# A graph layer on one core: transposed sums handed over in two halves, and seven more chunks with the short hand-over

## The chip, the core and the metric

The kernel runs on one core of a Trainium2 chip. The metric is the device time of one execution in microseconds. The median of 3 runs of the kernel before is 885.27 us (884.85 to 886.47).

## What is computed

```python
def ssp(t): return jax.nn.softplus(t) - LOG2
h = jnp.maximum(_layernorm(x), 0.0)            # x: 100000 x 128, float32
Wij = (ssp(edge_attr_20 @ W_f1 + b_f1) @ W_f2 + b_f2) * edge_weight[:, None]   # 25000 edges
x_ij = (h @ W_in2f)[dst] * Wij                 # gather one node row for each edge
agg = segment_sum(x_ij, src)                   # sum over edges with the same src (sorted by dst)
out = x + ssp(agg @ W_o1 + b_o1) @ W_o2 + b_o2
```

Only the rows that edges point at are normalised and multiplied by `W_in2f`. The product with `W_o1` is taken ahead of the sum into nodes, so that `agg` in memory already holds rows times `W_o1`, on top of a bias that it is cleared to.

## The kernel before

**Edge stage.** The 25000 edges are 49 chunks of 512, four tiles of 128 each (`CHUNKS`, `TPC`). GpSimd gathers the node rows of all 196 tiles first (L549), then scatters the messages (L563). In between, the other three engines run a loop over chunks. TensorE's `step(n)` (L786 on) does in this order: `sum_pairs(n-1)` (L754), which multiplies the messages of chunk n-1 by a matrix of equal sources, so that edges with one source inside a chunk are added up and come out transposed in the PSUM bank `ps_sumT`; `transpose_h(n)` (L740); `sum_rows(n-1)` (L765), the sums times `wo1`, four tiles with two instructions each; `sum_onward(n-1)` (L777), which carries sums of late tiles of the chunk before into this one; `in2f`, `filter_2` (L728, L725); `spread_last` (L783); and `filter_1` or, from chunk 20 on, `filter_1_rows` (L715, L721) for chunk n+1. ScalarE's `step(n)` does: log (L612), copy of the transposed sums to `sumT` (`evac_sumT`, L616), copy of the transposed h (L620), features (L589), copy of the finished rows into `rows_io` (L631), copy of g (L626), exp for chunk n+1 (L608), centring of chunk n+1 in four calls (L638). VectorE makes act1 (L1076), the matrices of equal sources (L1023), the messages (L1059), and `find_onward` (L1040).

**Why an add waits for an earlier add.** A scatter is an indirect DMA that adds rows to `agg`. Two of them in flight must not touch the same row, so each launch waits for the one `back` tiles before it (the wait in front of L563), and what could meet within that distance is added on the chip first. The distance is three tiles (`DISTANCE`) for chunks below `FAR_FROM`, which is 28, and four (`TPC`) from there on. With three, `sum_onward` needs three products (6 instructions at L777) and `find_onward` two comparisons; with four it needs six products (12 instructions) and three comparisons.

**SyncE's queue at the end of the edge stage** is one order written out by hand. Eight early loads of x go beside chunks 28 to 35. After the last features, 14 loads of x go into parts of `rows_io` whose messages have been scattered (`load_x_after`, L462 to L469; load of pair p waits until 2p+2 chunks are scattered, L466). Then SyncE waits for the sums of the last chunk (L475), issues five loads of x into `work_sb` and one, of pair 14, into `rows_io` (`plan_x`), waits in `low_final(0)` (L488) for 28 scattered chunks, and then issues the loads of `agg` (L460).

**Node stage.** 98 blocks of 1024 rows, each in two halves: load `agg` (7 slots), transpose on TensorE (L869), exp, log, min and max (L686, L691, L1231), times `wo2` (L728), add x (L1241), store (L484). Blocks 18, 41 and 66 (`LOWS`) may only be loaded when 35, 42 and all 49 chunks have been scattered. Loads of x go beside the stores (`x_beside`); with every fourth block a pair's load waits for its scatters: pair 15 with block 4, pair 16 with block 8, pair 17 with block 12, and so on to pair 23 with block 36.

Of the kernel before, what the change touches and what calls it, by code (L numbers as in the profile page):

```python
# [11 lines left out]
ACT = mybir.ActivationFunctionType  # L12
# [14 lines left out]
CHUNK = TPC * P  # L27
CHUNKS = -(-EDGES // CHUNK)
TILES = CHUNKS * TPC
GROUP = 7  # L30
# [17 lines left out]
ASLOTS = 7  # L48
NATURAL = 21
DISTANCE = 3  # L50
FAR_FROM = 4 * GROUP
PART = CHUNKS - NATURAL
PTILES = PART * TPC
LOWS = (18, 41, 66)
# [70 lines left out]
def gnn_layer(nc, x, src, dst, edge_attr, edge_weight, w_in2f, w_f1, b_f1, w_f2, b_f2, w_o1, b_o1, w_o2, b_o2, out):  # L125
# [4 lines left out]
    with ExitStack() as ctx:  # L130
# [7 lines left out]
        def sem(name):  # L138
            return ctx.enter_context(nc.semaphore(name))
# [33 lines left out]
        h, hT, g, soft1, sumT, act1, msg = (work_sb[:, k * CHUNK : (k + 1) * CHUNK] for k in range(7))  # L173
# [96 lines left out]
        ps_sumT = bank[6]  # L270
# [68 lines left out]
        sumT_sb = sem("sumT_sb")  # L339
# [186 lines left out]
        def _(gp):  # L526
# [27 lines left out]
            for t in range(TILES):  # L554
                chunk, j = divmod(t, TPC)
                if j == 0:
                    gp.wait_ge(msgs_ready, chunk + 1)
                    gp.wait_ge(rows_set, chunk + 1)
                back = TPC if chunk >= FAR_FROM else DISTANCE
                if t >= back:  # L560
# [17 lines left out]
        def _(act):  # L578
# [34 lines left out]

            def evac_sumT(n):
                act.wait_ge(paired, n + 1)
                act.activation(sumT[:, :], ps_sumT[:, :], ACT.Copy).then_inc(sumT_sb, 1)  # L616

            def evac_hT(n):
                act.wait_ge(hT_ps, n + 1)
# [21 lines left out]
            def step(n, first=False, ahead=2):  # L641
                log_1(n)
                if not first:
                    evac_sumT(n - 1)
                evac_hT(n)
                if ahead == 3:
                    cast_feats(n + 1)
                elif ahead >= 1:
                    evac_featT(n + 1)
                if ahead == 2:  # L650
                    copy_feats(n + 2)
                if not first:
                    evac_sum(n - 1)
                evac_g(n, first)
                if ahead >= 1:
                    exp_1(n + 1)
                    centre(n + 1)
# [18 lines left out]
            for n in range(NATURAL - 1, CHUNKS - 1):  # L676
                step(n, ahead=3)
            step(CHUNKS - 1, ahead=0)
            evac_sumT(CHUNKS - 1)
            evac_sum(CHUNKS - 1)  # L680

# [23 lines left out]
        def _(pe):  # L705
# [52 lines left out]
                mm.then_inc(paired, 1)  # L758

            def sum_rows(n, first=False):  # L760
                pe.wait_ge(sumT_sb, n + 1)
                if not first:
                    pe.wait_ge(msgs_ready, n)
                for j in range(TPC):
                    mm = pe.matmul(  # L765
                        ps_sum[:, j * D : (j + 1) * D], sumT[:, j * P : (j + 1) * P], wo1[:, :],
                        start=j == 0, stop=True, skip_group_check=True,
                    )
                if first:
                    mm.then_inc(sum_ps, 1)  # L770
# [15 lines left out]
            def step(n, first=False, second=False, ahead=True, moved=False, refilled=False, back=DISTANCE, back_next=DISTANCE):  # L786
                if not first:
                    sum_pairs(n - 1)
                transpose_h(n)
                if not first:  # L790
                    sum_rows(n - 1, first=second)
                if ahead and not moved:
                    transpose_feats(n + 1)
                if not first and not second:
                    sum_onward(n - 1, back)
                in2f(n, first)
                filter_2(n, first)
                if refilled:
                    pe.wait_ge(cols_set, 1)
                if not first:  # L800
                    spread_last(n, back_next)
                if ahead and moved:
                    filter_1_rows(n + 1)
                elif ahead:
                    filter_1(n + 1)
# [43 lines left out]
            with pe.Fori(3, NATURAL - 1) as n:  # L849
                step(n)  # L850
            with pe.Fori(NATURAL - 1, FAR_FROM) as n:
                step(n, moved=True)
            step(FAR_FROM, moved=True, back_next=TPC)
            with pe.Fori(FAR_FROM + 1, CHUNKS - 1) as n:
                step(n, moved=True, back=TPC, back_next=TPC)
            step(CHUNKS - 1, ahead=False, back=TPC, back_next=TPC)
            sum_pairs(CHUNKS - 1)
            sum_rows(CHUNKS - 1)
            sum_onward(CHUNKS - 1, TPC)

# [37 lines left out]
        def _(dve):  # L898
# [173 lines left out]
            def step(n, c, group, first=False, final=False, back=DISTANCE):  # L1072
                if not final:
                    lead(c, group)
                dve.wait_ge(log1, n + 1)
                dve.scalar_tensor_tensor(act1[:, :], soft1[:, :], LOG_CAP, ps_a1[:, :], ALU.min, ALU.max).then_inc(act1_sb, 1)  # L1076
                find_pairs(n, c, group, first)
                messages(n, c)
                if not first:
                    find_onward(n - 1, c, back)  # L1080
                if not final and c == GROUP - 1:
                    dve.wait_ge(msg_sb, TPC * (n + 1))
                    enter_group(group + 1)
# [86 lines left out]
            def set_moved():  # L1170
                dve.wait_ge(vals_ps, 1)
                cols = [ps_last[:, r * PTILES : (r + 1) * PTILES] for r in range(3)]
                own(dve.tensor_copy(dst_idx[:, moved], cols[0]))
                own(dve.tensor_copy(src_cols[:, 0, moved], cols[1]))
                own(dve.tensor_copy(weight[:, moved], cols[2]))
                own(dve.tensor_tensor(
                    by_chunk(src_cols[:, 1, moved]), by_chunk(src_cols[:, 0, moved]),
                    dump_row_1[:, :].rearrange("p (a j) -> p a j", a=1).to_broadcast([P, PART, TPC]), ALU.subtract,
                ))
                dve.nop().then_inc(cols_set, 1)  # L1180
# [24 lines left out]
            for c in range(GROUP):  # L1205
# [3 lines left out]
                elif c == 1:  # L1209
                    set_moved()  # L1210
            with dve.Fori(1, FAR_FROM // GROUP) as group:
                for c in range(GROUP):
                    step(group * GROUP + c, c, group)
            with dve.Fori(FAR_FROM // GROUP, GROUPS - 1) as group:
                for c in range(GROUP):
# [58 lines left out]
```

## Time and profile before

| what | value |
|---|---|
| median of 3 runs | 885.27 us |
| the profiled execution, own time | 886.41 us |
| its span | 884.3 us |
| TensorE busy | 723.9 us, 82% |
| VectorE busy | 635.3 us, 72% |
| GpSimd busy | 603.1 us, 68% |
| ScalarE busy | 532.4 us, 60% |
| DMA | 252.66 MB, mean 286 GB/s |

The profile is of one execution; its span is the time between the first and the last instruction, and 2.1 us lie around it. PE is TensorE's matmuls, PEld its weight loads, DVE VectorE, ACT ScalarE, POOL GpSimd, SPq the DMA queue of SyncE. A row of a timeline gives start, duration, engine, line, operation, tiles, count, and in brackets the idle time before it with the one who ended it.

### The profile page before, as it was taken

The numbers are of one execution on the slowest core, as the hardware profiler recorded it, in microseconds if no ns is written. First come the engines' busy times: TensorE is split into PE (matmuls) and PEld (weight loads), VectorE is DVE, ScalarE is ACT, GpSimd is POOL, SyncE is SP. The second block draws the span as 40 slices with busy tenths as digits, with TensorE's granted clock in tenths as the row PEclk, the third lists the DMA queues.
The fourth block names the chain that finished last, engine by engine and source line by source line (L and its number), as shares of the span: only waits on it lengthen the run. The fifth ranks groups of instructions, "written<-read, shape, count | busy, mean of one in ns | idle before, by whom it ended". The sixth has DMA issues, their size and how long they took to land.

```text
span 884.3 us, 17079 instructions
## 1 busy us (share of the span) xinstructions
PE 723.9 (82%) x5190; PEld 624.7 (71%) x5190; DVE 635.3 (72%) x2048; ACT 532.4 (60%) x988; POOL 603.1 (68%) x450
## 2 busy tenths in 40 slices
PE   1475599999999999999999489729776899699885
PEld 1133578877877777777777379629775898599885
DVE  8897677778778787787666358418665588669785
ACT  2444366566666665656566167518665688579784
POOL 7877777777777778888867877777736354646530
PEclk9998799999999999999999889969999899989998
DMA  6799899997256666555595699999999999999998
GB/s 169 245 362 355 308 399 410 408 406 290 65 113 124 130 129 105 72 77 79 68 309 105 161 332 365 358 357 361 359 375 419 353 418 419 418 418 419 420 419 329
DMA packets 107651, 252.66 MB, mean 286 GB/s; under 512 B 23874, under 2 KB 54017, under 8 KB 101334
## 3 DMA queue, kind: packets, MB, share of 16 engines
q1 hardware_dynamic: 73110, 226.44, 67.4%
q0 software_dynamic: 34496, 25.72, 18.8%
q8 instruction: 16, 0.26, 0.1%
q14 instruction: 29, 0.24, 0.1%
HBM read 133.90 MB, written 118.20 MB: 285 GB/s over the span
## 4 chain that ended last, share of the span: by engine, by line
PE 48%; DMA 22%; ACT 16%; DVE 7%; issue 3%; SPq 3%; ACTq 1%; DVEq 0%
PE bank L728 18%; DMA edge_sb<-agg 16%; PE bank L765 6%; PE bank L869 6%; ACT work_sb L638 5%; PE bank L777 5%; DVE rows_io L1158 3%; ACT work_sb L612 3%; PE bank L721 3%; PE ps_mask L728 3%; ACT work_sb L616 3%; ACT work_sb L608 2%; PE bank L725 2%; PE bank L715 2%; DMA out_dram<-rows_io 2%
## 5 line engine op out<-in xcount | busy, mean ns | idle before, releaser
L563 POOL DMA_INDIRECT agg<-rows_io,agg_idx x196 | 304.6, 1554 | 90.0 <-issue 47.5
L549 POOL DMA_INDIRECT rows_io<-in_x_dram,dst_idx x196 | 191.5, 977 | 61.3 <-issue 59.4
L1231 DVE SCALAR_TENSOR_TENSOR act<-act,bank 128x512 f32<-128x512 f32 x196 | 134.7, 687 | 125.4 <-ACT act L691 122.2
L686 ACT ACTIVATE act<-bank,ln 128x512 f32<-128x512 f32 x196 | 134.8, 688 | 119.2 <-PE bank L869 117.0
L869 PE MATMUL bank<-ident,edge_sb 128*128 128x128 f32 x784 | 123.5, 283 | 74.3 <-DMA edge_sb<-agg 74.3
L728 PE MATMUL bank<-wo,act 128*128 128x128 f32 x1176 | 158.8, 279 | 0.2 <-DVE act L1231 0.2
L728 PEld LDWEIGHTS bank<-wo,act 128*128 128x128 f32 x1176 | 153.3, 196 | 3.9 <-issue 0.4
L869 PEld LDWEIGHTS bank<-ident,edge_sb 128*128 128x128 f32 x784 | 94.1, 146 | 80.4 <-DMA edge_sb<-agg 63.0
L691 ACT ACTIVATE act<-act,half 128x512 f32<-128x512 f32 x196 | 139.5, 712 | 0.0
L754 PE MATMUL bank<-work_sb 128*128 128x512 f32 (+3 forms) x392 | 113.9, 433 | 0.4 <-DVE work_sb L1059 0.4
L754 PEld LDWEIGHTS bank<-work_sb 128*128 128x128 f32 x392 | 72.9, 190 | 53.1 <-issue 19.9
L574 POOL TENSOR_TENSOR rows_io<-rows_io,bo_rows 128x1024 f32<-128x1024 f32 x29 | 68.6, 2366 | 57.2 <-DMA rows_io<-in_x_dram 56.8
L1059 DVE SCALAR_TENSOR_TENSOR work_sb<-bank,per_edge,work_sb 128x128 f32<-128x128 f32 x196 | 55.2, 344 | 67.5 <-PE bank L728 67.2
L1023 DVE SCALAR_TENSOR_TENSOR work_sb<-edge_sb,per_edge,ps_mask 128x512 f32<-128x512 int32 x196 | 95.3, 541 | 0.0
L608 ACT ACTIVATE work_sb<-bank,ln 128x512 f32<-128x512 f32 x49 | 33.7, 687 | 84.4 <-PE bank L721 42.5
L765 PE MATMUL bank<-wo,work_sb 128*128 128x128 f32 x392 | 56.8, 288 | 21.5 <-ACT work_sb L616 21.5
L765 PEld LDWEIGHTS bank<-wo,work_sb 128*128 128x128 f32 x392 | 47.4, 191 | 33.1 <-ACT work_sb L616 33.1
L638 ACT ACTIVATE work_sb<-rows_io,minus_mean 128x128 f32<-128x128 f32 (+1 forms) x196 | 62.0, 389 | 5.6 <-DVE per_edge L1011 5.6
L1241 DVE TENSOR_TENSOR rows_io<-bank,rows_io 128x512 f32<-128x512 f32 x93 | 63.5, 683 | 0.0
L631 ACT ACTIVATE rows_io<-bank 128x512 f32<-128x512 f32 (+1 forms) x49 | 29.3, 597 | 53.7 <-PE bank L777 53.7
L831 PE MATMUL bank<-rows_io 128*80 128x512 bf16 x112 | 30.8, 409 | 30.1 <-ACT rows_io L598 21.7
L777 PE MATMUL bank<-rows_io,work_sb 128*128 (+1 forms) x414 | 54.1, 275 | 0.0
(164 smaller groups left out, 1200.1 us busy)
## 6 DMA issues: line engine op xcount, KB each, us to landing
agg<-clear_sb SPq DMA_DIRECT2D x49, 1024.0 KB
edge_sb<-agg SPq DMA_DIRECT2D x98, 512.0 KB, 14.9
rows_io<-in_x_dram SPq DMA_DIRECT2D x62, 512.0 KB, 14.5
out_dram<-rows_io SPq DMA_DIRECT2D x61, 512.0 KB, 14.4
edge_sb<-src_padded SPq DMA_DIRECT2D x49, 256.0 KB, 4.4
clear_sb<-in_x_dram SPq DMA_DIRECT2D x21, 512.0 KB, 9.8
out_dram<-clear_sb SPq DMA_DIRECT2D x21, 512.0 KB, 14.3
work_sb<-in_x_dram SPq DMA_DIRECT2D x12, 512.0 KB, 8.0
```

Of the source, the lines that this page charges most:

```text
L549: gp.indirect_dma_start(rows_io[:, t * D : (t + 1) * D], None, x[:, :], bass.IndirectOffsetOnAxis(dst_idx[:, t : t + 1], 0)).then_inc(gath ...
L563: gp.indirect_dma_start(agg[:, :], bass.IndirectOffsetOnAxis(agg_idx[:, t : t + 1], 0), rows_io[:, t * D : (t + 1) * D], None, compute_op= ...
L638: op = act.activation(h[:, j * P : (j + 1) * P], rows_io[:, tile_cols(t)], ACT.Relu, bias=minus_mean[:, bass.ds(t, 1)])
L686: act.activation(act2[u % RING][:, :], ps_z2[u % RING][:, :], ACT.Exp, bias=ln2[:, :]).then_inc(exp2, 1)
L691: act.activation(tile[:, :], tile[:, :], ACT.Ln, bias=half[:, :], scale=0.5).then_inc(log2, 1)
L728: mm = pe.matmul(tile, lhs[:, j * P : (j + 1) * P], w[:, :], start=parts is None, stop=True, skip_group_check=parts is not None)
L754: mm = pe.matmul(ps_sumT[:, j * P : CHUNK], msg[:, j * D : (j + 1) * D], pairs[j][:, :], start=j == 0, stop=True, skip_group_check=True,)
L765: mm = pe.matmul(ps_sum[:, j * D : (j + 1) * D], sumT[:, j * P : (j + 1) * P], wo1[:, :], start=j == 0, stop=True, skip_group_check=True,)
L777: mm = pe.matmul(ps_sum[:, to * D : (to + 1) * D], onward[i][:, to * P : (to + 1) * P], sent, start=False, stop=True, skip_group_check=True)
L869: tr = pe.transpose(ps_z2[u % RING][:, j * P : (j + 1) * P], agg_in_sb[slot][:, at : at + D], ident[:, :])
L1023: op = dve.scalar_tensor_tensor(pairs[j][:, :], src_all[:, c, j * P :], src_now[:, k : k + 1], ps_mask[:, 0 : CHUNK - j * P], ALU.is_equal ...
L1231: dve.scalar_tensor_tensor(act2[k][:, :], act2[k][:, :], LOG_CAP, ps_z2[k][:, :], ALU.min, ALU.max).then_inc(act2_sb, 1)
```

## The change

The copy of the transposed sums (L616) becomes two calls of 256 columns, each with its own increment of the semaphore `sumT_sb`. `sum_rows` waits for the first half before tile 0 and for the second before tile 2, and not for the whole before the first. And `FAR_FROM` goes from 28 to 35, so that chunks 28 to 34 are treated with a distance of three tiles, in GpSimd's waits, in TensorE's `sum_onward` and `spread_last`, and in VectorE's `find_onward`.

```diff
-FAR_FROM = 4 * GROUP
+FAR_FROM = 5 * GROUP
...
             def evac_sumT(n):
                 act.wait_ge(paired, n + 1)
-                act.activation(sumT[:, :], ps_sumT[:, :], ACT.Copy).then_inc(sumT_sb, 1)
+                for k in range(2):
+                    cols = slice(k * CHUNK // 2, (k + 1) * CHUNK // 2)
+                    act.activation(sumT[:, cols], ps_sumT[:, cols], ACT.Copy).then_inc(sumT_sb, 1)
...
             def sum_rows(n, first=False):
-                pe.wait_ge(sumT_sb, n + 1)
                 if not first:
                     pe.wait_ge(msgs_ready, n)
                 for j in range(TPC):
+                    if j % 2 == 0:
+                        pe.wait_ge(sumT_sb, 2 * n + j // 2 + 1)
                     mm = pe.matmul(
```

## Rows read from the trace of the kernel before

**Rows 1.** The page: what the DMA engines moved in 40 slices of 22.1 us.
```profile
GB/s 169 245 362 355 308 399 410 408 406 290 65 113 124 130 129 105 72 77 79 68 309 105 161 332 365 358 357 361 359 375 419 353 418 419 418 418 419 420 419 329
```

**Rows 2.** Windows: length, busy of PE, PEld, DVE, ACT, POOL, clock, DMA share, GB/s.
```profile
470.00:498.00 28.00, 25.92 (x176) 21.42 (x176) 19.05 (x85) 12.53 (x27) 23.43 (x16) 1.00 0.49 64
498.00:651.00 153.00, 109.19 (x857) 104.17 (x857) 82.95 (x129) 87.54 (x136) 116.16 (x75) 0.89 1.10 352
651.00:850.00 199.00, 168.62 (x1406) 163.21 (x1405) 145.65 (x227) 146.80 (x227) 101.91 (x44) 0.95 1.02 410
...
690.00:700.00 10.00, 10.00 (x79) 9.72 (x78) 7.08 (x12) 6.98 (x12) 0.00 (x0) 0.91 0.80 285
```

**Rows 3.** Chain that ended last (start, us, what), and landing of all `agg` loads.
```profile
501.93 9.54 DMA edge_sb<-agg
...
DMA to landing us min/median/max: 5.4/14.9/19.2
```

**Rows 4.** Timeline of SyncE's queue, 440 to 512 us.
```profile
445.63 37.38 SPq L446 DMA_DIRECT2D rows_io<-in_x_dram  x14
498.00 2.34 SPq L446 DMA_DIRECT2D work_sb<-in_x_dram  x5
500.58 0.33 SPq L446 DMA_DIRECT2D rows_io<-in_x_dram  x1
501.93 3.70 SPq L460 DMA_DIRECT2D edge_sb<-agg  x7
```

**Rows 5.** Line L563, the scatters, 256 to 495.5 us: durations, first and last start.
```profile
L563 POOL DMA_INDIRECT agg<-rows_io,agg_idx x120: 1552/1553/1626, 256.9 to 494.1; - x120
```

**Rows 6.** Line L563, 445 to 470 us: idle time until a landing, and landings.
```profile
  DMA agg<-rows_io,agg_idx: 7.9, 6
...
DMA to landing us min/median/max: 3.3/7.2/7.6
```

**Rows 7.** Line L563, 470 to 498 us: landings.
```profile
DMA to landing us min/median/max: 3.3/3.4/4.1
```

**Rows 8.** Line L563, 505 to 536 us: landings.
```profile
DMA to landing us min/median/max: 4.2/7.5/8.3
```

**Rows 9.** Timeline of one chunk with a distance of four tiles.
```profile
340.12 0.58 ACT L616 ACTIVATE work_sb<-bank 128x512 f32<-128x512 f32 x1
...
340.75 1.16 PE L765 MATMUL bank<-wo,work_sb 128*128 128x128 f32 x8 [0.44 <-ACT work_sb L616]
...
341.75 1.50 PE L777 MATMUL bank<-rows_io,work_sb 128*128 x12
...
345.26 1.08 PE L721 MATMUL bank<-feat_rows,w_parts 97*128 97x512 f32 x2
...
346.37 0.69 ACT L608 ACTIVATE work_sb<-bank,ln 128x512 f32<-128x512 f32 x1 [1.53 <-PE bank L721]
...
346.96 1.26 ACT L638 ACTIVATE work_sb<-rows_io,minus_mean 128x128 f32<-128x128 f32 x4
...
349.37 0.38 PE L765 MATMUL bank<-wo,work_sb 128*128 128x128 f32 x1 [0.44 <-ACT work_sb L616]
```

**Rows 10.** Timeline, L765 in two chunks running with a distance of three tiles.
```profile
307.68 1.16 PE L765 MATMUL bank<-wo,work_sb 128*128 128x128 f32 x8 [0.44 <-ACT work_sb L616]
...
315.57 1.16 PE L765 MATMUL bank<-wo,work_sb 128*128 128x128 f32 x8 [0.44 <-ACT work_sb L616]
```

**Rows 11.** Line L584, ScalarE's copies of 128 columns out of PSUM: ns.
```profile
L584 ACT ACTIVATE featT<-bank x21: 263/273/275, 55.9 to 245.6; 80x128 f32<-80x128 f32 x21
```

**Rows 12.** Timelines: scatter 144, loads of x with pairs 17 and 23; last scatter.
```profile
542.35 1.55 POOL L563 DMA_INDIRECT agg<-rows_io,agg_idx  x1 [0.30 <-issue]
...
564.08 5.58 SPq L446 DMA_DIRECT2D rows_io<-in_x_dram  x2
...
672.88 0.34 SPq L446 DMA_DIRECT2D rows_io<-in_x_dram  x1
...
L563 POOL DMA_INDIRECT agg<-rows_io,agg_idx x196: 1552/1553/1639, 256.9 to 649.7; - x196
```

## The prediction

> **What bounds the kernel now.** I read the slices of the page first, then the windows by stage, the chain that ended last, and only then the timelines of the engines around the seam between the stages.
>
> The GB/s line shows two kernels in one [rows 1]. The edge stage runs from about 92 to 498 us; from 221 us on, when the clearing of `agg` is through (slices 11 to 22), it moves 65 to 130 GB/s but for one bump of 309 and the last slice. From 498 us the node stage runs at 350 to 420. By windows, the mean DMA share is 0.49 from 470 to 498, 1.10 from 498 to 651 and 1.02 from 651 to 850, at 64, 352 and 410 GB/s [rows 2]. So the node stage is bound by bytes: it must read `agg` and most of `x` and write `out`, and its rate is 352 GB/s while scatter-adds run beside it and 418 to 420 once they are through. There is one hole, 690 to 700, at 0.80 and 285 GB/s [rows 2]. The chain agrees: behind 498 it goes through loads of `agg`, the first of them 9.54 us long [rows 3].
>
> The edge stage is bound by a ring of TensorE and ScalarE. In one chunk [rows 9]: TensorE's L765 (the sums times `wo1`) starts at 340.75 after 0.44 us of idle time that L616 ended; then L777, the products of `h`, and L721 to 346.34; ScalarE takes up exp at 346.37, centres from 346.96, takes the log, copies the transposed sums (L616), and the next L765 starts at 349.37. The period is 8.62 us. Where three tiles back are enough it is 315.57 - 307.68 = 7.89 us [rows 10]. TensorE idles 0.44 us a round, so a faster ScalarE leg may give up to 0.44 and no more.
>
> The seam decides what a shorter edge stage is worth, and SyncE's queue shows it [rows 4]. Fourteen loads of x into spent message rows begin at 445.63 and are spread over 37.38 us, because load k waits until the scatters of chunks up to 2k+1 have landed. At 498.00, when the last chunk's sums are done, five loads go out, at 500.58 one more, and from 501.93 the loads of `agg`. That one load is pair 14 of `plan_x`: it waits for 30 chunks to be scattered. Launch number 120 of the scatters goes out at 494.1 [rows 5], and in this quiet stretch a launch takes 3.4 us to land [rows 7], so 497.5. **The scatters are thus only half a microsecond ahead of the edge stage at the seam.** GpSimd is not waiting for the edge stage: it runs 1.55 us + 0.30 us a launch, its own pace.
>
> **The change, part by part.**
>
> (a) Two halves. A copy of 512 columns takes 0.58 us [rows 9], one of 128 columns 273 ns [rows 11]: 0.80 ns a column, so one of 256 takes about 375 ns. TensorE is released 0.58 - 0.375 = 0.20 us sooner; the bounds are 0.10 (the half costs 480) and 0.30 (it costs no more than 128 columns). The second half ends some 0.1 us later than the whole did, under the four instructions of the first two tiles (half of 1.16 us) [rows 9]. ScalarE then starts the next copy 0.1 us later; this is hidden, since ScalarE waits 1.53 us for TensorE ahead of exp [rows 9], and if that cover were gone it would cost 0.1 a chunk. VectorE follows the ring. So 48 x 0.20 = 9.6 us off the edge stage, bounds 4.8 and 14.4.
>
> (b) `FAR_FROM` from 28 to 35. In chunks 28 to 34 TensorE runs 6 instructions instead of 12 at L777, and VectorE one comparison less: 7 x (8.62 - 7.89) = 5.1 us [rows 9, 10]. The price is on GpSimd: launches 113 to 140 now wait for the one three back, not four. At a pace of 1.86 us that allows 5.6 us to land. In the quiet stretch landing takes 3.4 us and nothing is lost. Under load it takes 7.2 us [rows 6] or 7.5 us [rows 8], so three launches take 7.5 us or more, about 2.6 us each against 2.04 now (153 us for 75 launches) [rows 2].
>
> Together the edge stage ends at 497.9 - 14.7 = 483.2 us (bounds 478 and 488). What is late next? The five x loads go at once, about 483.5 to 486. Then SyncE stands at pair 14, and **the loads of `agg` and all stores are queued behind that wait**. Scatter 120 cannot have landed before 497.5 however early the edge stage is over. And it will be later, as the five loads and the fourteenth (482.7) now fall on launches 114 to 120. The pattern for that is the burst at 445: 13 loads within 22.5 us cost GpSimd 7.9 us in six waits, less 6 x 0.30 that it pays anyway, 6.1 us [rows 6]. Six loads: 6.1 x 6/13 = 2.8 us; bounds 0 (the launches slip through) and 6.1 (the wait three back costs as much at once). So launch 120 goes at 496.9, and lands 3.4 us later at 500.3, the six loads (3.1 MB, 9 us at 352 GB/s) being through by 493. Pair 14 goes then, and `agg` 1.35 us later as now [rows 4], at 501.7. That is where it already stands, 501.93. What differs is the queue ahead of it: one load of x, not six.
>
> The sum, in DMA time at the end of the node stage:
> five loads of 0.524 MB moved ahead into idle time, 2.62 MB at 419 GB/s: -6.3 us;
> the queue begins to be full at 500.3 instead of 498.0, 2.3 us x 352/419: +1.9 us;
> GpSimd is 2.8 us later, so 1.5 more scatters fall behind the seam. One costs the bulk about (419 - 352 + 33) GB/s x 2.04 us = 0.2 MB, 0.5 us (33 being what the scatter itself carries: 64 KB in 2.0 us): +0.7 us.
> Net **-3.7 us**. Against the profiled execution, 886.41 us, this is 882.7; the median of before is 1.1 us lower, so I name **881.6 us**.
>
> The longer waits of launches 121 to 140 under load add, 17 x 0.65 = 11 us (from 2.0 to 2.65 for those behind launch 123), and with the 2.8 from above GpSimd ends some 14 us later than at 651. I cost that at nothing, since the same scatters take the same DMA time, earlier or later; the cover is the slack of those who wait for them. Pair 17 needs launch 144, now at 542.35, then at about 557 and landed near 565; SyncE asks at 564.08 now and would at 560 [rows 12]. A stall of 5 us, hidden by some 9.5 us of DMA backlog (a load of `agg` takes 14.9 us to land in the median and 5.4 at the least) [rows 3]. The last pair waits for launch 192, near 664 then, and is asked for at 672.88 now [rows 12], 669 then. If these covers were gone, each microsecond would cost one.
>
> A rule bears on this. Beside bulk loads a launch took 7.2 and 7.5 us in two stretches of quite different backlog, 3.4 without [rows 6 to 8]. The Trainium skill, "DMA: Bandwidth & Descriptors", section "Queues, rings and completion order", says that each DMA engine goes round-robin between its queues, packet by packet. By that a scatter shares with the bulk queue but never stands behind its backlog; the trace agrees, and it keeps the third rival small. If it stood behind the backlog instead, landing would take up to the 14.9 us of an `agg` load.
>
> **The rivals.**
>
> *The full amount comes through.* If the node stage moved with the edge stage, 14.7 us x (352 - 33)/419 = 11 us would be gained, 875. The wait for 30 chunks speaks against it; it could hold only where no scatter stands in between. What may come is the case without loss on GpSimd: the seam at 497.5, -6.3 - 0.4 = -6.7 us, 878.6. For it: 5.6 us are allowed, and if the loads drain fast only two or three launches are slowed. Chance 0.13.
>
> *The split gives little.* TensorE starts no sooner, because the semaphore or the half's fixed cost eats it. The edge stage ends at 493, the five loads go until 495.4, launch 120 at 494.1 lands under load, 7.2 us later, near 501.5 to 502: 3.8 us late. -6.3 + 3.2 = -3.1, and with the tail of the scatters about -2: 883.2. Chance 0.12.
>
> *The scatters become the bound, slower.* The place is pair 14 on SyncE. If the six loads cost GpSimd the full 6.1 us, and launch 120 itself lands under load, it is there at 494.1 + 6.1 + 7.2 = 507.4: 9.4 us late, +7.9, and 3.3 scatters more behind the seam, +1.6, against -6.3: **+3.2 us**, 888.5. It decides from about 504.5 on, where the late start (6.5 us, +5.4, and +0.9 for scatters) eats the five loads. Against it: the loads are done by 493. For it: the short hand-over is what makes a slow landing count. Chance 0.15.
>
> *It does little in the end.* The hole at 690 to 700 comes from an order written out in SyncE's program and can grow or shrink by its own 3.2 us (10 us x 133/418) when the backlog ahead of it differs, and a stall of SyncE at pair 16, 17 or 23 can outlast the backlog. Then what the seam gave is given back: within 1.8 us of 885.3. Chance 0.15.
>
> **How the numbers follow.** Forecast 0.45 (-2 to -5.5 us: 880 to 883.3), full 0.13, split weak 0.12, slower 0.15, given back 0.15. Range: from 878.5, which takes in most of the case without loss on GpSimd, to 887, which takes in what is given back and the mild part of the slower case. What a measurement can tell from no change is about 0.2%, 1.8 us. Faster by more: 0.45 x 0.95 + 0.13 + half of the weak split = 0.62; slower by more 0.15; within 0.23.
>
> **What would show it.** L765 starts 7.7 us apart in the early chunks, with some 0.24 us of idle time before it, and 7.7 in chunks 28 to 34; the last L777 ends near 483. The five loads into `work_sb` go out at once, and then a gap of over 10 us on SyncE until pair 14, released by a scatter. Launch 120 at 496 to 498. The first `agg` load at 501 to 502, landing in about 5 us instead of 9.5. The scatters end 10 to 16 us later. DMA share at 1 from there. Wrong would be: `agg` loads long before 497 (I misread the wait), launch 120 after 500 (the slower case), or holes in the DMA share in the node stage that are not there now.

## The result, and the profile after

The changed kernel takes 884.2 us in the median of 12 runs (881.24 to 887.92), the kernel before 885.87 us beside it. The ratio is 0.9974, with a 95% interval of 0.9962 to 0.9986: 1.2 to 3.4 us less. That is inside the range on record, on the forecast side, and by the ratio (-2.3 us) about 0.6 of the forecast -3.7 us; the difference of the two medians is smaller, 1.7 us. The named 881.6 us was missed by 2.6 us, of which 0.6 us is that the kernel before took 885.87 us here and not 885.27. The profiled run, 881.83 us, is one of its quickest, and this matters below.

From the page of the changed kernel, what was moved in 40 slices of 22.0 us:

```profile
GB/s 169 239 365 362 310 401 411 407 405 298 65 123 117 151 148 82 82 67 83 160 225 82 248 320 361 358 357 361 357 358 409 339 417 418 419 417 419 420 420 333
```

The quiet half of the edge stage is shorter, slice 23 (484 to 506 us) moves 248 GB/s instead of 161, and from slice 24 on nothing has changed in kind [rows 1]: 360 while scatters run, 418 after.

The edge stage of the changed kernel. First line L618, the copy in halves (the lines have moved by two or three), with the shortest, median and longest duration in ns. Then the timeline of one round, chunk 28 or later, now with three products:

```profile
L618 ACT ACTIVATE work_sb<-bank x98: 360/367/384, 88.9 to 480.5; 128x256 f32<-128x256 f32 x98
```
```profile
330.55 0.69 ACT L608 ACTIVATE work_sb<-bank,ln 128x512 f32<-128x512 f32 x1 [1.48 <-PE bank L723]
...
332.92 0.63 ACT L618 ACTIVATE work_sb<-bank 128x256 f32<-128x256 f32 x2
333.34 1.16 PE L768 MATMUL bank<-wo,work_sb 128*128 128x128 f32 x8 [0.23 <-ACT work_sb L618]
333.45 0.59 ACT L622 ACTIVATE work_sb<-bank 128x512 f32<-128x512 f32 x1
...
334.33 0.83 PE L780 MATMUL bank<-rows_io,work_sb 128*128 x6
...
338.23 0.69 ACT L608 ACTIVATE work_sb<-bank,ln 128x512 f32<-128x512 f32 x1 [1.48 <-PE bank L723]
```

Exp comes round in 338.23 - 330.55 = 7.68 us, against 8.62 and 7.89 before [rows 9, 10]. TensorE's idle time is 0.23 us instead of 0.44. Both halves together take 0.63 us, and the next copy starts 0.53 us after the first half, 0.05 us later than before; nobody notices.

The seam on SyncE's queue in the changed kernel:

```profile
432.39 47.38 SPq L446 DMA_DIRECT2D rows_io<-in_x_dram  x14
483.32 2.37 SPq L446 DMA_DIRECT2D work_sb<-in_x_dram  x5
497.38 0.33 SPq L446 DMA_DIRECT2D rows_io<-in_x_dram  x1
498.72 7.94 SPq L460 DMA_DIRECT2D edge_sb<-agg  x8
```

Against [rows 4]: the edge stage is over 14.7 us sooner (498.00 to 483.32), the single load of pair 14 goes 3.2 us sooner (500.58 to 497.38), the loads of `agg` the same 3.2 us. The other 11.5 us of the shorter edge stage ended in a new wait of SyncE, for scatter 120.

This profile had luck: its scatter 112 left 3.1 us sooner than before (476.1 against 479.2), and so scatter 120 went out at 493.9, as before, though GpSimd had waited on the way. A second profile of the same kernel (884.19 us, near the median) is the one to read. Here are its scatters up to number 120 (durations, first and last start), its queue at the seam, and all its scatters:

```profile
L563 POOL DMA_INDIRECT agg<-rows_io,agg_idx x120: 1552/1553/1641, 256.9 to 496.5; - x120
```
```profile
484.07 2.68 SPq L446 DMA_DIRECT2D work_sb<-in_x_dram  x5
499.98 0.33 SPq L446 DMA_DIRECT2D rows_io<-in_x_dram  x1
501.33 7.89 SPq L460 DMA_DIRECT2D edge_sb<-agg  x8
```
```profile
L563 POOL DMA_INDIRECT agg<-rows_io,agg_idx x196: 1552/1553/1641, 256.9 to 660.3; - x196
```

Scatter 120 at 496.5, pair 14 at 500.0, `agg` at 501.3, where 496.9, 500.3 and 501.7 were forecast. The seam is as predicted; what is missing from the gain is behind it. The windows of the kernel before, and then of this second profile (columns as in [rows 2]):

```profile
483.00:498.00 15.00, 13.37 (x87) 10.47 (x84) 11.16 (x49) 5.24 (x12) 12.56 (x9) 1.00 0.52 70
498.00:528.00 30.00, 15.50 (x120) 14.96 (x121) 9.79 (x15) 13.98 (x22) 23.45 (x16) 0.77 1.07 326
528.00:548.00 20.00, 20.00 (x171) 19.52 (x170) 16.74 (x26) 16.81 (x27) 14.29 (x10) 1.00 1.10 353
...
640.00:670.00 30.00, 25.03 (x203) 23.57 (x203) 18.56 (x29) 19.78 (x31) 13.98 (x9) 1.00 1.07 385
670.00:710.00 40.00, 29.75 (x231) 28.38 (x230) 22.65 (x36) 22.91 (x36) 20.60 (x9) 0.87 0.97 383
```
```profile
483.00:498.00 15.00, 0.00 (x0) 0.00 (x0) 0.00 (x0) 0.23 (x1) 10.42 (x7) 0.60 0.86 240
498.00:528.00 30.00, 19.95 (x156) 19.70 (x160) 13.66 (x21) 17.34 (x27) 19.06 (x14) 0.80 0.97 286
528.00:548.00 20.00, 19.84 (x167) 19.52 (x169) 16.76 (x26) 16.82 (x27) 11.91 (x8) 1.00 1.07 363
...
640.00:670.00 30.00, 21.22 (x167) 19.59 (x169) 17.72 (x28) 16.74 (x26) 19.69 (x13) 1.00 1.11 364
670.00:710.00 40.00, 29.89 (x228) 29.05 (x232) 21.91 (x34) 23.18 (x36) 23.52 (x11) 0.87 0.95 377
```

In bytes, length times the difference in GB/s: -0.22 MB from 470 to 483, +2.55 from 483 to 498, -1.20 to 528, +0.20 to 548, +0.09 to 640, -0.63 from 640 to 670, -0.24 from 670 to 710. The sum, +0.55 MB, is 1.3 us at 419 GB/s; between these two executions it was 2.2 us, so the balance is a rough one.

### The profile page after: what moved, and what is told of

Same layout as the page of the kernel before. It is cut to its first block, busy times and chain, and to the rows that moved or that the text cites. A ratio compares the mean times of both kernels' runs of the same rounds, so it can differ in the third digit from the quotient of the medians.

```text
span 880.0 us, 16992 instructions
## 1 busy us (share of the span) xinstructions
PE 719.7 (82%) x5141; PEld 620.1 (70%) x5141; DVE 631.4 (72%) x2034; ACT 535.1 (61%) x1037; POOL 602.7 (68%) x450
## 4 chain that ended last, share of the span: by engine, by line
DMA 34%; POOL 23%; PE 18%; issue 9%; DVE 7%; ACT 4%; SPq 3%; ACTq 0%; DVEq 0%; POOLq 0%
DMA agg<-rows_io,agg_idx 18%; POOL agg L563 14%; DMA edge_sb<-agg 14%; POOL rows_io L549 9%; PE bank L730 7%; PE bank L872 5%; DVE rows_io L1161 3%; PE ps_mask L730 2%; DMA edge_sb<-in_edge_attr_dram 1%; PE bank L768 1%; ACT work_sb L640 1%; PE bank L727 1%; DVE stats L976 1%; ACT rows_io L597 1%; SPq L446 1%
## 5 line engine op out<-in xcount | busy, mean ns | idle before, releaser
L563 POOL DMA_INDIRECT agg<-rows_io,agg_idx x196 | 304.8, 1555 | 97.5 <-DMA agg<-rows_io,agg_idx 48.8
L730 PEld LDWEIGHTS bank<-w,work_sb 128*128 128x128 f32 x392 | 52.4, 194 | 1.9
```

The lines of the kernel that those rows point to most:

```text
L563: gp.indirect_dma_start(agg[:, :], bass.IndirectOffsetOnAxis(agg_idx[:, t : t + 1], 0), rows_io[:, t * D : (t + 1) * D], None, compute_op= ...
L730: mm = pe.matmul(tile, lhs[:, j * P : (j + 1) * P], w[:, :], start=parts is None, stop=True, skip_group_check=parts is not None)
```

## The experiments

Each kernel was timed beside the kernel before, in three sessions on three chips; the median of the kernel before was 887.35, 886.67 and 887.42 us. Ratios are to it, with the 95% interval. Times of different sessions are compared by their ratios.

### Each part alone

The two halves with `FAR_FROM` as before:

```diff
-FAR_FROM = 5 * GROUP
+FAR_FROM = 4 * GROUP
```

> The two halves alone, FAR_FROM stays at 28. Theory (the seam is set by the later of two things, the last sums and scatter 120, and what is gained is the five loads of x that leave the queue ahead of agg): edge stage over at 488 (498.0 - 9.6), the five loads there, pair 14 at 498 to 500, agg loads 1.35 us later, and a gain of 2 to 4 us against before, about that of both parts together (1.7 to 4.5), as scatter 120 holds both. Rival (the edge stage's length comes through one to one): two thirds of what both parts give. Rival (the split gives nothing): edge stage over at 497.9, no gain.

Measured: 883.1 us, 0.9961 (0.9945 to 0.9976), 3.5 us less by the ratio. The queue at the seam:

```profile
487.47 2.43 SPq L446 DMA_DIRECT2D work_sb<-in_x_dram  x5
498.25 0.33 SPq L446 DMA_DIRECT2D rows_io<-in_x_dram  x1
499.60 6.98 SPq L460 DMA_DIRECT2D edge_sb<-agg  x8
```

The edge stage is over at 487.47, 10.5 us sooner: the split gives 0.22 us a chunk. Pair 14 waits for its scatter, as expected.

`FAR_FROM` at 35 with the whole copy:

```diff
-FAR_FROM = 4 * GROUP
+FAR_FROM = 5 * GROUP
```

> FAR_FROM at 35 alone, the copy stays whole. Theory: edge stage over at 492.8 (497.9 - 5.1), the five loads until 495.4 fall upon scatter 120 itself (launched at 494), which takes 7 us to land: pair 14 near 501, agg loads near 502.4 with one load ahead of them. Gain 1.5 to 3 us. Rival (the short hand-over costs on GpSimd what it gives on the ring): no gain or slower; scatters over 10 us later at their end.

Measured: 885.1 us, 0.9989 (0.9975 to 1.0003): not told apart from no change, less than expected. Its queue at the seam, in a profile of 887.99 us, slower than the median:

```profile
493.75 2.27 SPq L446 DMA_DIRECT2D work_sb<-in_x_dram  x5
504.48 0.33 SPq L446 DMA_DIRECT2D rows_io<-in_x_dram  x1
505.83 7.96 SPq L460 DMA_DIRECT2D edge_sb<-agg  x8
```

The edge stage is 4.2 us shorter and the `agg` loads go 3.9 us later than before. Here the five loads fall on scatter 120 itself, as expected, and it takes longer than I allowed (504.5, not 501). With 10.5 and 4.2 the two parts add up to the 14.7 us seen at the end of the edge stage, but not in the time. The sum fits better than one may count on: over all profiles the edge stage ended 9.0 to 11.6 us sooner with the halves and `FAR_FROM` 28 (six profiles) and 13.4 to 14.7 us sooner with the halves and 35 (four).

### The two halves beside the changed kernel, and the short hand-over's price by itself

The changed kernel and the two halves again, on one chip:

> The changed kernel as it is, on the same chip as the three others of this comparison: the measure for them. Expected -0.2 to -0.4% against before.

> The two halves alone again, beside the changed kernel. Theory (the short hand-over in chunks 28 to 34 takes back on GpSimd what it gives on the ring, since scatter 120 holds the seam): as fast as the changed kernel or up to 2 us faster. Rival (both parts add up): 2 us slower than the changed kernel.

Measured: 884.23 us, 0.9974 (0.9965 to 0.9984) for the changed kernel; 882.21 us, 0.9951 (0.9938 to 0.9964) for the halves alone. **Moving `FAR_FROM` makes the kernel 2 us slower** where both were timed side by side; by the ratios of the earlier timings (0.9974 and 0.9961) it is 1.2 us, within their intervals. To see why, the halves alone with nothing but GpSimd's waits made short, so that the price is paid and the gain on the ring is not had:

```diff
-                back = TPC if chunk >= FAR_FROM else DISTANCE
+                back = TPC if chunk >= 5 * GROUP else DISTANCE
```

> The two halves, the edge stage with FAR_FROM 28 on TensorE and VectorE, but GpSimd's waits three back until chunk 34: the cost of the short hand-over without its gain on the ring. Theory: the stretch of launches 113 to 140 takes 8 to 12 us longer, scatter 120 lands 1 to 4 us later than with the two halves alone, and the time is 1 to 3 us above theirs. Rival (later scatters cost nothing, they only move): within 0.5 us of the two halves alone.

Measured: 884.31 us, 0.9971 (0.9959 to 0.9983). That is 2.1 us above the halves alone and within 0.1 us of the changed kernel: in the timed result the ring's 4.2 us are worth nothing, and the waits cost 2.1. This is the price of all the short waits, those ahead of the seam and those behind it together. Scatters of the halves alone from 500 to 536 us, their number with first and last start, idle time until a landing, and the time to land; then the same with the short waits:

```profile
L563 POOL DMA_INDIRECT agg<-rows_io,agg_idx x18: 1552/1553/1572, 499.6 to 533.9; - x18
...
  DMA agg<-rows_io,agg_idx: 3.5, 4
...
DMA to landing us min/median/max: 6.1/7.8/8.6
```
```profile
L563 POOL DMA_INDIRECT agg<-rows_io,agg_idx x15: 1552/1553/1554, 500.0 to 535.5; - x15
...
  DMA agg<-rows_io,agg_idx: 11.3, 6
...
DMA to landing us min/median/max: 3.2/7.2/8.9
```

From launch to launch that is 34.3/17 = 2.02 us against 35.5/14 = 2.54 us. The windows of the two, halves alone first:

```profile
498.00:528.00 30.00, 22.25 (x174) 21.97 (x179) 15.63 (x25) 19.09 (x30) 23.98 (x16) 0.84 1.05 314
528.00:548.00 20.00, 18.62 (x156) 18.15 (x158) 15.51 (x26) 15.61 (x25) 14.12 (x10) 1.00 1.10 357
640.00:670.00 30.00, 23.78 (x188) 22.14 (x191) 19.29 (x31) 19.34 (x30) 14.58 (x8) 1.00 1.06 393
```
```profile
498.00:528.00 30.00, 20.56 (x156) 20.24 (x160) 13.67 (x21) 17.30 (x27) 19.34 (x13) 0.77 0.97 282
528.00:548.00 20.00, 19.84 (x168) 19.52 (x169) 16.76 (x26) 16.80 (x27) 11.69 (x8) 1.00 1.08 370
640.00:670.00 30.00, 21.26 (x167) 19.62 (x170) 17.30 (x27) 16.69 (x27) 19.93 (x13) 1.00 1.10 365
```

With fewer scatters in the first 30 us one would look for more other bytes; there are 0.96 MB less, at a DMA share of 0.97. Most of this is the later start: this profile's `agg` loads begin at 500.7, those of the halves alone at 498.1, and 2.6 us at 352 GB/s are 0.9 MB. (The short waits explain 2.0 of the 2.6 us, 16.9 instead of 14.9 us from scatter 112 to 120; the rest is chance.) The first profile of the changed kernel shows the same from the other side: its `agg` loads begin at 498.72, and it moved 316 GB/s in these 30 us with 13 scatters, where the halves alone moved 314 with 16. So three scatters fewer brought hardly any other bytes; what they leave is not taken up. In the next 20 us 0.26 MB come back, and from 640 to 670, where the late scatters now stand in the full stretch, 0.84 MB are missing. This last holds in all profiles: 356 to 370 GB/s from 640 to 670 in the six with short waits up to chunk 34, 381 to 397 in the eight others.

### The wait at the seam

If the wait for scatter 120 holds the seam, taking that load out from ahead of the `agg` loads must give the rest of the edge stage's gain, and must give nothing to the kernel before, where it was no wait. In both:

```diff
-X_AHEAD = 1
+X_AHEAD = 0
```

The changed kernel:

> The changed kernel with X_AHEAD = 0: the load of pair 14 is no longer ahead of the agg loads on SyncE's queue, but beside the first stores. Theory (that wait holds the seam): agg loads go at about 486.5, right behind the five loads, TensorE's first transposes of the node stage at 495 to 497 instead of 504; gain against before 6 to 10 us in all (up to 11, less what TensorE's pace leaves unused at the start). Rival (the node stage is bound by the scatters' end or by its own cuts): agg loads earlier, but the end within 1 us of the changed kernel.

Measured: 881.55 us, 0.9930 (0.9911 to 0.9949), 5.8 us less than before, a little under the 6 to 10 expected. The `agg` loads start at 488.35. The kernel before:

> The kernel before with X_AHEAD = 0. Theory: pair 14 was ready 0.5 us ahead of the edge stage's end, so the wait cost nothing here: agg loads at 501.4 instead of 501.9, time within 1 us of before. Rival (the order of this load matters by itself, for its slot or its share of the DMA engines): over 2 us faster or slower also here.

Measured: 887.21 us, 0.9998 (0.9988 to 1.0008), with the `agg` loads at 501.13. The same edit is worth nothing where the edge stage is the later of the two, and 0.44% where the scatter is (0.9930 beside 0.9974, from two sessions, with intervals that do not meet). This settles the wait.

The same order with the two halves and `FAR_FROM` 28:

> The two halves, FAR_FROM 28, and the load of pair 14 not ahead of the agg loads. Agg loads then start when the edge stage ends, near 491. Theory of the seam: 5 to 6 us faster than before, and at most 1 us slower than with FAR_FROM 35 and the same order (-6.2 us, 881.55), as the shorter edge stage there (5 us) is paid for with later scatters. Rival: with the wait out of the way the 5 us come through: 3 to 4 us slower than that one.

Measured: 878.42 us, 0.9905 (0.9890 to 0.9920). The expectation was too small, and its rival has fallen: the longer edge stage is not slower but, by the ratios of two sessions, some 2 us faster. Its queue, and then what is moved from 640 to 670 by it and by the one with `FAR_FROM` 35:

```profile
488.57 2.68 SPq L446 DMA_DIRECT2D work_sb<-in_x_dram  x5
492.26 12.15 SPq L460 DMA_DIRECT2D edge_sb<-agg  x8
```
```profile
640.00:670.00 30.00, 24.00 (x189) 22.52 (x194) 19.27 (x30) 18.76 (x30) 14.83 (x8) 1.00 1.06 395
```
```profile
640.00:670.00 30.00, 20.48 (x161) 19.03 (x163) 17.72 (x28) 16.77 (x26) 20.77 (x14) 1.00 1.11 358
```

The `agg` loads go 4 us later than with 35 (488.35 there), but the last scatter goes at 644.7 instead of 664.9, and that goes with 1.1 MB in this window. (In this profile scatter 112 left as early as 474.0, 5.8 us ahead of the one with 35; in the second profile of the same kernel the last scatter goes at 649.5, and the window has 387 GB/s.)

There is a second cost with 35. SyncE's waits for scatters behind 503 us in the one with `FAR_FROM` 35 (total us, how many, longest), and what it and then the one with 28 move from 548 to 578:

```profile
SPq L466 <- DMA agg<-rows_io,agg_idx: 29.4, 6, 11.7
```
```profile
548.00:578.00 30.00, 12.22 (x76) 11.49 (x78) 8.47 (x14) 7.78 (x12) 21.18 (x14) 0.73 1.08 328
```
```profile
548.00:578.00 30.00, 13.11 (x102) 12.17 (x104) 11.60 (x18) 10.47 (x17) 23.07 (x16) 0.91 1.11 356
```

With 28 there is no such wait. Once pair 14 no longer holds the node stage back, it reaches the loads of the later pairs sooner than the late scatters do; the longest wait ends near 547, and 0.84 MB are missing here, 2 us at 419 GB/s. That the waits cause this gap is read from one profile; no run tests it.

### Is less of the short hand-over still better, and does it cost through SyncE's waits?

Four last runs beside each other, all with the two halves. `FAR_FROM` 21 with pair 14 beside the stores:

```diff
-FAR_FROM = 4 * GROUP
+FAR_FROM = 3 * GROUP
```

> The two halves, pair 14 not ahead of the agg loads, and FAR_FROM at 21: seven chunks fewer with the short hand-over, edge stage 5 us longer, over near 493. Theory (short hand-over pays only where nobody saturates the DMA engines, and launches 85 to 112 are hit by the 14 loads at 436): GpSimd loses up to 4 us less there, but agg loads now start 5 us later: 1 to 3 us slower than with 28. Rival (the node stage's start does not count any more): within 0.5 us of 28.

The changed kernel, asking for pairs 16 to 23 with every fifth block:

```diff
-PAIR_BLOCKS = 4
+PAIR_BLOCKS = 5
```

> The changed kernel with PAIR_BLOCKS = 5: SyncE asks for pairs 16 to 23 later (every fifth block), so that late scatters don't hold its queue. Theory (late scatters cost through these waits on SyncE): the wait for scatters on SyncE falls from 63 us in total to below 50, and the time is 1 to 2 us below that of the changed kernel, that is -0.4 to -0.5% against before. Rival (they cost only at pair 14 and as DMA work at the end): within 0.5 us of the changed kernel (-0.26%).

Both edits of order and the two halves:

> The two halves, FAR_FROM 28, pair 14 beside the stores, PAIR_BLOCKS = 5: a candidate for the fastest. Theory: with the scatters 10 us earlier than in the changed kernel these waits hold little (33 us in total, most of it ahead of 490), so within 0.5 us of the same with PAIR_BLOCKS 4.

And the fastest so far again:

> The two halves, FAR_FROM 28, pair 14 beside the stores, once more beside the three others: -0.8 to -1.0% against before, as measured before (0.9905).

| run | us | ratio | 95% interval |
|---|---|---|---|
| `FAR_FROM` 21, pair 14 beside the stores | 882.0 | 0.9939 | 0.9915 to 0.9962 |
| changed kernel, every fifth block | 884.38 | 0.9970 | 0.9955 to 0.9984 |
| `FAR_FROM` 28, pair 14 beside the stores, every fifth block | 880.11 | 0.9908 | 0.9885 to 0.9930 |
| `FAR_FROM` 28, pair 14 beside the stores | 878.92 | 0.9905 | 0.9883 to 0.9926 |

With 21 the `agg` loads start at 495.9 and the time is 3.1 us above that of 28; the step from 21 to 28 pays, the step from 28 to 35 does not. A likely reason, which no run isolates, is what a scatter meets: the short waits of chunks 21 to 27 fall ahead of 480 us, where they cost GpSimd about 5 us (between 436 and 480 it sat 1.8 us until a landing with 21, 6.8 with 28), while those of chunks 28 to 34 reach into the node stage. Asking for the pairs later gave 880.11 us with 28, not told apart from 878.92.

In the changed kernel, asking later for the pairs changes nothing either (0.9970 beside 0.9974), though SyncE's total wait for scatters falls. That wait in the changed kernel (second profile), and with every fifth block:

```profile
SPq L466 <- DMA agg<-rows_io,agg_idx: 63.3, 11, 13.7
```
```profile
SPq L466 <- DMA agg<-rows_io,agg_idx: 52.6, 8, 12.6
```

Most of both totals lies in the edge stage and at pair 14. Behind 503 us it is this in the changed kernel, and with every fifth block there is none:

```profile
SPq L466 <- DMA agg<-rows_io,agg_idx: 6.3, 3, 2.7
```

So in the changed kernel the late scatters cost nothing through those waits of the node stage, as the prediction had it; my expectation for this run, that they do, was wrong. They cost at pair 14 and as DMA work in a stretch that has none to spare. With `FAR_FROM` 35 and pair 14 beside the stores this may not hold: there the same waits came to 29.4 us.

## Why the prediction was right, and where not

**The ring.** Right in mechanism and size. A half takes 367 ns (375 predicted), TensorE's idle time went from 0.44 to 0.23 us, the edge stage ended 13.9 us sooner in the second profile and 14.7 in the first (14.7 predicted; by parts 10.5 and 4.2, where 9.6 and 5.1 were predicted).

**The wait at pair 14.** Right, and shown by the pair of runs with that load out of the way: 0.44% where the scatter is late, nothing where it is not. The loads of `agg` stand where they did, 501.3 and 501.9. (In the first profile they went at 498.72.)

**GpSimd's loss ahead of the seam.** Right in size. Scatters 112 to 120 are 17.7 us apart in the second profile, 14.9 before: 2.8 us, as predicted.

**The term that was mis-sized is what the node stage does behind the seam.** The prediction counted 2.3 us of late start at 352 GB/s, 0.81 MB, and held the queue to be full from then on. It is not: in the second profile the DMA share is 0.97 in the first 30 us instead of 1.07, and 1.20 MB are missing. With the five loads gone there are only eight `agg` loads to issue, then SyncE waits for TensorE. The five loads had been a filler; about 0.5 MB more than the late start explains is missing, a fifth of the 2.55 MB that was moved ahead. The first profile agrees: pair 14 went 0.6 us before 498.0 there, by which 0.2 MB more should have moved, and 0.3 MB less did. By an estimate at 419 GB/s this is 1.2 us, most of the 1.4 us by which the forecast was too large.

**The step that failed is the short hand-over's later waits, costed at nothing "since the same scatters take the same DMA time, earlier or later".** That holds only while the others take up what a slow scatter leaves, and while nothing of it falls from idle into full time. Neither is so: fewer scatters in the first 30 us brought hardly any other bytes, and the last scatter goes 10.6 us later (660.3 against 649.7; "some 14" were predicted), into the full stretch, where 0.63 MB or 1.5 us are missing and the sum had 0.7 us. The backlog and the slack of the pairs, which I named as the cover, did hold in the changed kernel; they were the wrong cover to ask for, and with pair 14 moved they seem to be gone. By the runs all short waits together cost 2.1 us, and as the seam does not let the ring's gain of (b) through, part (b) is a loss of about 2 us inside a change that gains 2.3. How the 2.1 us divide between the waits ahead of the seam, which the prediction did cost, and those behind it is not shown by a run.

**The rivals.** "The full amount comes through" did not happen, and with the wait moved it does so in part: 5.8 us with 13.4 us of shorter edge stage, 8.3 us with 9.4. "The split gives little" is refuted (0.22 us a chunk). "The scatters become the bound, slower" named the right place, but its point, pair 14 at 504.5, is reached only with `FAR_FROM` 35 alone (504.48), and that run was within the measurement of no change. "It does little in the end" (within 1.8 us of 885.3) has the time on its side: 884.2 lies there and not in the forecast's own 880 to 883.3, while the gain of 2.3 us by the ratio is just within the forecast's 2 to 5.5. Its cause came in small: 0.24 MB from 670 to 710, and no stall at a pair that cost time. That the result lies inside the whole range owes something to the width of the range.

**The rule behind the landings.** The Trainium skill, "DMA: Bandwidth & Descriptors", section "Queues, rings and completion order", says that each DMA engine takes turns between the queues that have work for it, a packet at a time; by that a scatter shares with bulk loads and does not stand behind them. Between 500 and 536 us scatters landed in 7.0 to 7.8 us in the median, with queues of different length (6.3 with `FAR_FROM` 35 alone), and none took over 9.4: the traces agree. With `FAR_FROM` 35 alone, though, scatter 120 met five loads just issued and took 9 us, where I had counted on the median of 7.2.

**A version that beats both.** The two halves, `FAR_FROM` left at 28, and pair 14 beside the stores (`X_AHEAD` 0): 878.42 and 878.92 us in two sessions, ratio 0.9905 in both: 8.4 us less than before, where the change gives 2.3.

## What to carry to other kernels

When two chains meet at a point, read how far apart they are before speeding up one: here the scatter landed 0.5 us ahead of the edge stage's end and some 3 us ahead of the load that waits for it, so that of 14 us won on one chain 11 to 13 went into waiting for the other. A load in a queue that is issued by hand should not stand with its own wait ahead of loads that don't need it. And work that uses idle transfer time is free only until the busy stage begins: whatever slows it moves a part of it into full time, so its price is what is left over at the seam, not the length of its waits. Once one wait is out of the way, read the next ones again: a cover that held with the old start may not hold with the new one.

## What the runs showed of the hardware

The scatters' pace is not the same from execution to execution. Scatter 112 left at 479.2 us before, and between 473.5 and 480.4 in the thirteen other profiles (474.0 and 479.4 in two of the same kernel, `FAR_FROM` 28 with pair 14 beside the stores), though GpSimd waits for hardly anything but earlier scatters. With two profiles of one kernel, pair 14 went at 497.38 and 499.98 and the times were 881.83 and 884.19 us. That one follows from the other is likely, but two profiles don't show it; what they do show is that one profile can flatter a change of this size by 2 us, and that the same kernel moved 316 or 286 GB/s in its first 30 us of node stage.

ScalarE's copy out of PSUM took 273, 367 and 578 ns for 128, 256 and 512 columns (the first with 80 partitions, the others with 128), and the second of two copies added 0.26 us to the first: cutting a copy in two cost ScalarE 0.05 us, less than the 0.1 I had allowed.
